# Graph attention on one core: operands of VectorE moved from SBUF to PSUM

**Profile.** One profiled execution on the slowest core, in us unless ns is written; L12 is line 12 of the kernel. 1 busy time (PEld: TensorE's weight loads), 2 busy tenths in 40 slices (PEclk: granted clock), 3 DMA queues, 4 the chain that ended last, 5 costly groups with the idle time before them and its releaser, 6 DMA issues. The chain is left out here.

```text
span 4207.6 us, 80761 instructions
## 1 busy us (share of the span) xinstructions
PE 3465.8 (82%) x14114; PEld 2064.9 (49%) x14115; DVE 2681.6 (64%) x6070; ACT 1523.2 (36%) x5001; POOL 2764.3 (66%) x2782
## 2 busy tenths in 40 slices
PE   6967777777787787777798999999898999999986
PEld 3434444444443443444455555555555555555554
DVE  4223333333234444444799999999649999999987
ACT  2300000000000000000566666666236666666662
POOL 0067777777477777776677777777007777777761
PEclk9978988988877777777899999999999999999999
DMA  5444444444233343343677777777127777777760
GB/s 163 131 144 125 125 134 124 124 134 125 91 115 115 114 119 114 115 119 105 192 205 204 208 206 207 206 203 209 48 83 211 206 204 207 206 206 206 205 174 25
DMA packets 250024, 647.30 MB, mean 154 GB/s; under 512 B 65428, under 2 KB 107027, under 8 KB 244839
## 3 DMA queue, kind: packets, MB, share of 16 engines
q0 software_dynamic: 176128, 541.37, 44.4%
q1 hardware_dynamic: 65843, 78.80, 6.0%
q10 hardware_dynamic: 7908, 25.70, 1.8%
HBM read 577.78 MB, written 67.85 MB: 153 GB/s over the span
## 5 line engine op out<-in xcount | busy, mean ns | idle before, releaser
L968 POOL DMA_INDIRECT c_rows<-table,c_index x1368 | 1305.9, 955 | 594.8 <-issue 305.5
L1067 PE MATMUL bank<-c_rows,c_onehot 128*128 128x256 f32 x2736 | 1066.1, 504 | 423.7 <-DMA c_rows<-table,c_index 324.3
L1067 PEld LDWEIGHTS bank<-c_rows,c_onehot 128*128 128x128 f32 x2736 | 549.9, 234 | 942.5 <-DMA c_rows<-table,c_index 412.3
L857 POOL DMA_INDIRECT t1a_rows<-table,t1a_index x688 | 717.5, 1043 | 413.8 <-ACT t1a_index L839 206.6
L996 DVE TENSOR_TENSOR OWN<-OWN,bank 128x256 f32 x684 | 288.2, 421 | 991.6 <-PE bank L1067 942.4
L857 POOL DMA_INDIRECT t0a_rows<-table,t0a_index x688 | 718.7, 1045 | 244.8 <-issue 176.2
L1309 PE MATMUL bank<-t0a_weighted,t0a_straight_onehot 128*128 128x288 f32 x1376 | 417.3, 426 | 29.0 <-DVE t0a_weighted L1252 27.8
L1309 PE MATMUL bank<-t1a_weighted,t1a_straight_onehot 128*128 128x288 f32 x1376 | 417.3, 426 | 28.8 <-DVE t1a_weighted L1252 27.4
L1284 PE MATMUL bank<-QUERY,t0a_turned_onehot 128*128 x2064 | 293.0, 277 | 35.0 <-issue 31.6
L1284 PE MATMUL bank<-QUERY,t1a_turned_onehot 128*128 x2064 | 291.6, 276 | 33.6 <-issue 31.8
L989 DVE TENSOR_TENSOR c_onehot<-iota_free,local 128x256 f32<-128x256 f32 x684 | 287.0, 420 | 41.0 <-PE bank L1067 19.9
(11 more groups left out here) (300 smaller groups left out, 4783.4 us busy)
## 6 DMA issues: line engine op xcount, KB each, us to landing
c_rows<-table,c_index POOLq DMA_INDIRECT x1368, 2.8
table<-p_stage ACTq DMA_DIRECT2D x20, 1008.0 KB
table<-c_stage SPq DMA_DIRECT2D x20, 1008.0 KB
t0a_resets<-step_resets SPq DMA_DIRECT2D x344, 32.1 KB
t1a_resets<-step_resets SPq DMA_DIRECT2D x344, 32.1 KB
t0a_rows<-table,t0a_index POOLq DMA_INDIRECT x688, 3.8
t1a_rows<-table,t1a_index POOLq DMA_INDIRECT x688, 3.8
table<-c_stage SPq DMA_DIRECT2D x20, 504.0 KB
```

The costliest lines, as they stand in the source:

```text
L857: nc.gpsimd.indirect_dma_start(out=rows[:, U.slot, u, 0:width], out_offset=None, in_=table, in_offset=bass.IndirectOffsetOnAxis(ap=index_n ...
L968: nc.gpsimd.indirect_dma_start(out=rows[:, U.slot, u, :], out_offset=None, in_=table, in_offset=bass.IndirectOffsetOnAxis(ap=index_now[:, ...
L1067: last = nc.tensor.matmul(bank[U.r % 2][:, 0:D], onehot[:, U.slot, u, :], rows[:, U.slot, u, :], start=(u == 0), stop=(u == STEPS - 1))
```

**Starting point.**

| | us |
|---|---|
| time, median of 3 runs | 4211.83 (4211.35 to 4213.62) |
| the profiled execution | 4209.35 |
| its span | 4207.6 |
| VectorE busy, 2000 to 2900 us (first attention layer) | 829.94 of 900 |
| TensorE busy, same stretch | 802.54 of 900 |
| ScalarE busy, same stretch | 601.19 of 900 |
| GpSimd busy, same stretch | 679.94 of 900 |

**Task.**

```python
kw = where(etype == 0, k[src] @ Watt[:, 0], k[src] @ Watt[:, 1])
m  = where(etype == 0, v[src] @ Wmsg[:, 0], v[src] @ Wmsg[:, 1])
a  = (kw * q[dst]).sum(-1) * pri[:, etype].T / sqrt(D)
amax = segment_max(a, dst)
ea = exp(a - amax[dst])
att = ea / segment_sum(ea, dst)[dst]
h = segment_sum(m * att[:, :, None], dst).reshape(n, H * D)
```

**Modification.** The addition to `AGG` reads the sums from their PSUM bank; ScalarE copies only the last 32 partitions of them, of which one row is stored. The exponentials are made twice: into bank 7, which the messages now read, and into the column beside the messages. The forward scan writes into the second half of bank 3, and the backward scan reads it there. Distances have one bank in place of two. TensorE's next sums into a bank wait for the addition, not for the copy, and its sums and its copies of scores wait for the second exponential.

```diff
@@ -1149,7 +1149,6 @@
                 index_now = t("index", [P, RING, STEPS], I32)
                 resets = t("resets", [P, 2, EDGES + 1])
                 scores = t("scores", [P, 2, STEPS, BATCH, H])
-                forth = t("forth", [P, 2, EDGES])
                 guard = t("guard", [P, 2, EDGES])
                 minus_ident = t("minus_ident", [P, P])
                 weighted = t("weighted", [P, 2, BATCH, STEPS, H, HW])
@@ -1166,13 +1165,15 @@
                 scores_turned, forth_ready, guard_ready = s("scores_turned"), s("forth_ready"), s("guard_ready")
                 scores_moved, guard_turned, weights_ready = s("scores_moved"), s("guard_turned"), s("weights_ready")
                 ends_kept, measured, straight_ready = s("ends_kept"), s("measured"), s("straight_ready")
+                weights_kept = s("weights_kept")
                 ready, cleared, loaded = s("ready"), s("cleared"), s("loaded")
                 block = ph.enter_context(nc.Block())
 
                 q_bank, sum_bank = (bank[0], bank[1]), (bank[5], bank[6])
-                distance_bank, score_bank, guard_bank = (bank[2], bank[7]), bank[3], bank[4]
+                distance_bank, weight_bank = bank[2], bank[7][:, 0:EDGES].rearrange("p (u c h) -> p u c h", u=STEPS, c=BATCH)
+                score_bank, forth, guard_bank = bank[3][:, 0:EDGES], bank[3][:, EDGES:2 * EDGES], bank[4]
                 flat_resets = step_resets.rearrange("k e -> (k e)").rearrange("(o n) -> o n", o=1)
-                LAG, MADE = BATCH, 2
+                LAG, MADE, LAST_QUARTER = BATCH, 2, slice(P - 32, P)
 
                 @block.sync
                 def _(sp):
@@ -1237,7 +1238,7 @@
                             agg = AGG[:, done.tile(dve), :].rearrange("p a c -> p (a c)")
                             dve.wait_ge(sums_kept, done.n + 1)
                             need(dve, added, done.n)
-                            v.tensor_tensor(agg, agg, sums[:, done.c, :], ALU.add).then_inc(added, 1)
+                            v.tensor_tensor(agg, agg, sum_bank[done.r % 2][:, 0:H * HW], ALU.add).then_inc(added, 1)
 
                         if U.exists:
                             dve.wait_ge(multiplied, U.n + 1)
@@ -1251,19 +1252,19 @@
                             into = weighted[:, late.turn, late.c]
                             v.tensor_tensor(into[:, :, :, 0:DH],
                                             rows[:, late.slot, :, D:2 * D].rearrange("p u (h d) -> p u h d", h=H),
-                                            into[:, :, :, DH:HW].to_broadcast([P, STEPS, H, DH]),
+                                            weight_bank[:, :, late.c, :, None].to_broadcast([P, STEPS, H, DH]),
                                             ALU.mult).then_inc(messages_ready, 1)
 
                         if U.c == BATCH - 1 and U.exists:
                             dve.wait_ge(resets_in[t], (U.fills * 16 * BATCH))
                             dve.wait_ge(scores_turned, U.w + 1)
                             need(dve, guard_ready, U.w)
-                            v.tensor_tensor_scan(forth[:, t, :], resets[:, t, 0:EDGES], score_bank[:, 0:EDGES],
+                            v.tensor_tensor_scan(forth, resets[:, t, 0:EDGES], score_bank,
                                                  -BIG, ALU.add, ALU.max).then_inc(forth_ready, 1)
                             dve.wait_ge(forth_ready, U.w + 1)
                             need(dve, guard_turned, U.w - 1)
                             need(dve, ends_kept, U.w - 1)
-                            v.tensor_tensor_scan(guard[:, t, ::-1], resets[:, t, EDGES:0:-1], forth[:, t, ::-1],
+                            v.tensor_tensor_scan(guard[:, t, ::-1], resets[:, t, EDGES:0:-1], forth[:, ::-1],
                                                  -BIG, ALU.add, ALU.max).then_inc(guard_ready, 1)
                     over_units(dve, step, late=LAG + 2)
 
@@ -1286,12 +1287,12 @@
                                                             start=(k == 0), stop=(k == PARTS - 1))
                             last.then_inc(queried, 1)
                         if ahead.exists:
-                            into = distance_bank[ahead.r % 2]
+                            into = distance_bank
                             terms = edge_terms[:, ahead.turn]
                             first = ahead.c * EDGES
                             if ahead.c == 0:
                                 pe.wait_ge(terms_in[ahead.turn], ahead.fills * 16)
-                            need(pe, onehot_ready, ahead.n - 1)
+                            need(pe, onehot_ready, ahead.n)
                             nc.tensor.matmul(into[:, 0:EDGES], node_terms[:, :], terms[:, first:first + EDGES],
                                              start=True, stop=True).then_inc(distanced, 1)
                         if U.c == 0 and U.shift(-LAG).exists:
@@ -1304,7 +1305,9 @@
                         if late.exists:
                             pe.wait_ge(messages_ready, late.n + 1)
                             pe.wait_ge(straight_ready, late.n + 1)
-                            need(pe, sums_kept, late.n - 1)
+                            need(pe, added, late.n - 1)
+                            if late.c == 0:
+                                pe.wait_ge(weights_kept, late.w + 1)
                             for u in range(STEPS):
                                 last = nc.tensor.matmul(sum_bank[late.r % 2][:, 0:H * HW],
                                                         straight_onehot[:, late.c, u * P:u * P + P],
@@ -1313,13 +1316,13 @@
                             last.then_inc(summed, 1)
                         if U.c == BATCH - 1 and U.exists:
                             pe.wait_ge(scored, U.n + 1)
-                            need(pe, forth_ready, U.w)
+                            need(pe, guard_ready, U.w)
                             for u in range(STEPS):
                                 last = nc.tensor.transpose(score_bank[:, u * P:u * P + P],
                                                            scores[:, t, u].rearrange("p c h -> p (c h)"), ident[:, :])
                             last.then_inc(scores_turned, 1)
 
-                            need(pe, weights_ready, U.w)
+                            need(pe, weights_kept, U.w)
                             for u in range(STEPS):
                                 last = nc.tensor.matmul(guard_bank[:, u * P:u * P + P], ident[:, :],
                                                         scores[:, t, u].rearrange("p c h -> p (c h)"),
@@ -1336,11 +1339,14 @@
                         o = 1 - U.turn
                         if U.c == 0 and U.shift(-LAG).exists:
                             act.wait_ge(guard_turned, U.w)
+                            need(act, messages_ready, U.n - BATCH)
+                            nc.scalar.activation(bank[7][:, 0:EDGES], guard_bank[:, 0:EDGES],
+                                                 ACT.Exp).then_inc(weights_ready, 1)
                             need(act, summed, U.n - 2 * BATCH)
                             nc.scalar.activation(weighted[:, o, :, :, :, DH],
-                                                 guard_bank[:, 0:STEPS * P].rearrange(
+                                                 guard_bank[:, 0:EDGES].rearrange(
                                                      "p (u c h) -> p c u h", u=STEPS, c=BATCH),
-                                                 ACT.Exp).then_inc(weights_ready, 1)
+                                                 ACT.Exp).then_inc(weights_kept, 1)
                             before = U.shift(-LAG)
                             seen = ENDS_SEEN[:, before.w, :] if before.fixed else ENDS_SEEN[:, bass.ds(before.w, 1), :].rearrange("p a k -> p (a k)")
                             act.wait_ge(guard_ready, U.w)
@@ -1348,7 +1354,7 @@
                         if ahead.exists:
                             act.wait_ge(distanced, ahead.n + 1)
                             need(act, queried, ahead.n - BATCH + 1)
-                            nc.scalar.activation(turned_onehot[:, ahead.c, :], distance_bank[ahead.r % 2][:, 0:EDGES],
+                            nc.scalar.activation(turned_onehot[:, ahead.c, :], distance_bank[:, 0:EDGES],
                                                  ACT.Relu, bias=1.0, scale=-1.0).then_inc(onehot_ready, 1)
                         if made.exists:
                             need(act, straight_ready, made.n)
@@ -1363,10 +1369,10 @@
                         if done.exists:
 
                             act.wait_ge(summed, done.n + 1)
-                            need(act, added, done.n - BATCH + 1)
                             if not done.fixed or done.n >= BATCH:
                                 act.wait_ge(row_out[done.c], done.w * 16)
-                            nc.scalar.copy(sums[:, done.c, :], sum_bank[done.r % 2][:, 0:H * HW]).then_inc(sums_kept, 1)
```

(2 more changed lines are left out.)

**After the run.** Run time went up by 1.2%.

| | before | changed |
|---|---|---|
| time, median, us | 4211.66 (4 runs, 4211.35 to 4213.62) | 4262.22 (4 runs, 4261.54 to 4263.03) |
| span of the profiled execution, us | 4207.6 | 4260.7 |
| VectorE busy, 2000 to 2900 us | 829.94 | 796.54 |
| ScalarE busy, same stretch | 601.19 | 673.10 |
| TensorE busy, same stretch | 802.54 | 777.76 |

The changed kernel is slower: the ratio to before is 1.0118, 95% interval 1.0102 to 1.0134, or 50.6 us by the medians.

The account below looks back on a forecast made before the run. The prediction took VectorE as the bound in both attention layers, with idle time between its instructions also setting the time. It summed 4212 + 52 (added exponential) - 6 (given back) = 4258 us, range 4225 to 4280 us.

Parts of the forecast that it names:

- VectorE is the bound, and its one regular wait has no slack: Both attention layers: VectorE busy 830 of 900 us; addition L1240 waits 0.41 us a batch for ScalarE's copy, without slack.
- The added exponential delays that chain by 0.28 to 0.39 us in a batch, 48 to 67 us: ScalarE, ahead of the copy: a second exponential of 256 elements lengthens each of 172 batches by 0.28 to 0.39 us.
- No instruction leaves the chain; the copy of a quarter of the partitions waits and lasts as before: ScalarE's chain to the addition: nothing removed; the copy has a quarter of the partitions but as many elements in each.
- What is given back is 6 us: shorter instructions of VectorE, and messages that have their weights earlier: VectorE: messages 6 ns shorter, 4 us over 688; about as little for additions and scans; earlier weights worth a few us.
- The sum: Whole kernel: 4212 us before, plus 52, minus 6, gives 4258 us.
- The single distance bank and the later release of the sum banks fall on waits with slack: PSUM banks: should cost nothing, since PE's next use of them comes after ScalarE and VectorE are through.
- The strongest way to the other side, additions and messages shorter by 50 ns each: VectorE: PSUM operands save 50 ns on 688 additions and 688 messages, 69 us, giving 4195 us; chance of faster 0.10.

Follow-up runs that it names:

- both edits undone: Changed kernel with one exponential a batch, messages reading it from SBUF, and all 128 partitions of the sums copied: 4199.38 us, ratio to before 0.9976.

**Why the prediction was right.**

The forecast was 4258 us, slower by about 46 us; the kernel took 4262.22 us for 4211.66 us. The loss is on the side and near the size that was forecast. The main cause of the loss is the second exponential that ScalarE makes in each batch of four groups. It stands at the head of ScalarE's work, in the way of the copy of the sums that VectorE's addition already waited for once in a batch, of which there are 172 in the two layers. With the second exponential alone taken out of the changed kernel the time fell to 4221.81 us, by 40 us; with it alone put into the kernel before, the time rose from 4209.72 to 4246.94 us, by 37 us.

- **VectorE is the bound, and its one regular wait has no slack.** Right. The wait of the addition for ScalarE's copy grew from 0.41 to 0.92 us in a batch, and 172 times the growth of the whole batch in the traces (10.891 to 11.195 us) is 52 us, against 50.6 us measured. The wait grew by more than the batch (0.51 for 0.30 us) because VectorE came to it 0.17 us sooner: 0.14 us of that is a wait of the messages for their weights, which had come in every batch and is gone.
- **The added exponential delays that chain by 0.28 to 0.39 us in a batch, 48 to 67 us.** Right in its mechanism, slightly too large: the traces show 0.266 us, which is 46 us. What counted was the distance between the starts of two ScalarE instructions, not the length of one (0.37 us), since neighbours overlap. In the Trainium skill, "ScalarE: Activation LUTs", section "What ACT_TABLE_LOAD costs", it is stated that back-to-back activations overlap by about 93 ns. The traces agree: the added exponential lasts 0.37 us and the next instruction starts 0.28 us after it, an overlap of 0.09 us; behind one-hot activations of 0.39 us it is 0.11 us.
- **No instruction leaves the chain; the copy of a quarter of the partitions waits and lasts as before.** This step failed. Its length was forecast well (391 ns for 385 ns), but the narrow copy does not overlap with its neighbours: it starts 0.44 us after the instruction before it instead of 0.32 us, and that lies on the chain once in a batch, 0.12 x 172 = 20 us. With all 128 partitions copied again the changed kernel took 4242.58 us, 18 to 20 us less; with 64 partitions, 4263.01 us.
- **What is given back is 6 us: shorter instructions of VectorE, and messages that have their weights earlier.** Too small, and in part for another reason. With one exponential and the full copy, the rest of the change took 4199.38 us for 4209.72 us, a gain of 10 us. The messages' operand in PSUM, 678 ns for 685 to 688 ns, adds some 6 us: from the waiting addition to the next backward scan it is 6.616 us with it, and 6.652 without, 0.036 x 172. The earlier weights brought nothing. The messages had waited for them in every batch, not seldom, but VectorE now spends that time in the wait of the addition that follows.
- **The sum.** 46 (exponential) + 20 (narrow copy) - 10 - 6 = 50 us, for 50.6 measured. The forecast had 52 - 6 = 46. That the two lie 4 us apart is partly luck: 20 us of missed cost against 10 us of missed gains and an exponential set 6 us too high.
- **The single distance bank and the later release of the sum banks fall on waits with slack.** Borne out as far as it matters: the kernel that keeps both, with one exponential and the full copy, is faster than before.
- **The strongest way to the other side, additions and messages shorter by 50 ns each.** It did not come: they are shorter by 4 and 7 ns. In the Trainium skill, "VectorE: DVE Perf Modes", section "The perf-mode tier table (the rule you actually need)", fp32 `tensor_tensor` runs in the same 1x mode from SBUF and from PSUM; the traces agree, with 679 ns for the product out of PSUM and 685 ns for the messages out of SBUF.

The gain of 10 us with one exponential and the full copy comes mainly from the exponential starting 0.066 us sooner in a batch, and the cause of that stays open. TensorE's product with the queries starts sooner by as much. In the kernel before, that product had idle time put down to issue ahead of it in all 37 batches between 2300 and 2700 us (14.4 us); in the changed kernel in 18 (10.5 us). Whether the moved operands, the single distance bank or the moved waits bring that was not taken apart.

**What to carry to other kernels.**

Before adding work to an engine that looks idle (ScalarE was busy 601 of 900 us), follow the bound engine's regular wait back through that engine. Where that engine works almost without a pause up to what is waited for, as here, an instruction added ahead costs its distance from start to start in every round, here 0.27 us in a batch, however idle the engine is elsewhere. And leaving out partitions did not shorten ScalarE's copy (391, 393 and 385 ns for 32, 64 and 128 partitions); it even cost some 20 us, so the distance from start to start is to be read, not only the mean length.

**What the runs showed of the hardware that was not expected.**

A ScalarE copy of the last 32 or 64 partitions between instructions of 128 partitions did not overlap with either neighbour. Start to start it was 0.44 us ahead of the copy and 0.41 us behind it, against 0.32 and 0.28 us with 128 partitions. So a narrow copy holds ScalarE for about 0.25 us more. ScalarE's busy time between 2000 and 2900 us is 673 us with it and 609 us with all partitions copied, the rest of the changed kernel being the same. A narrow copy that begins at partition 0 was not run, so whether the number of partitions or their start does it is open.

GpSimd's gathers were shorter in the kernels in which VectorE's second operands lie in PSUM. The groups of GpSimd between 2300 and 2700 us, first of the changed kernel:

```profile
L857 POOL DMA_INDIRECT t0a_rows<-table,t0a_index x286 | 270.2, 945 | 129.9 <-issue 73.6 <-DVE t0a_weighted L1253 53.3 <-ACT t0a_index L839 3.0
```

then of the kernel with both edits undone, in which the messages alone read two operands from SBUF:

```profile
L857 POOL DMA_INDIRECT t0a_rows<-table,t0a_index x296 | 297.7, 1006 | 104.3 <-issue 76.9 <-DVE t0a_weighted L1253 27.3
```

The mean was 1051 ns before, with additions, messages and backward scan all reading SBUF twice, then 1006 ns, and 945 ns with none of them. In the Trainium skill, "GPSIMD Engine Reference", section "1. Specifications", GpSimd's interface to SBUF is shared with VectorE, with contention from VectorE instructions that have two SBUF inputs. The order of the three means agrees. Two runs show that the operands are not all of it: with messages from SBUF and the narrow copy the mean was 963 ns, and in the kernel before with the exponential added, where no operand had moved, 1080 ns. The shorter gathers brought nothing for the time, for VectorE's list of waits names no gather.
